# Storing the last half batch of y in five DMAs of spaced rows instead of one

### What does this kernel compute?

```python
# x: (8, 512, 2048) f32; one adapter id for each of the 8 batches
h  = einsum('bnr,bor->bno', einsum('bni,bri->bnr', x, B[ids]), A[ids])   # rank 16
q  = einsum('bi,ki->bk', h.mean(axis=1), Wq)
coeffs = softmax(einsum('bk,ek->be', q, lora_keys) / sqrt(128))          # 8 experts
base   = einsum('bsi,oi->bso', h, W_org)
delta  = einsum('be,bser,ero->bso', coeffs, einsum('bsi,eir->bser', h, lora_down), lora_up)
y = x + base + delta
```

### Which lines change?

The second half of batch 7 was one DMA of 128 rows. It is now five DMAs, all issued after the same wait: the even rows (64), the rows that leave 1 on division by 4 (32), those that leave 3 on division by 8 (16), then those that leave 7 on division by 8, in rows 0 to 63 (8) and in rows 64 to 127 (8). Every DMA adds 16 to the same semaphore, and the final wait is for all of them.

```diff
+        LAST_ROWS = ((0, P, 2), (1, P, 4), (3, P, 8), (7, P // 2, 8), (P // 2 + 7, P, 8))
...
-            for n in range(NB * XH - HALVES, NB * XH):
+            for n in range(NB * XH - HALVES, NB * XH - 1):
                 if n // XH not in WHOLE_Y or n % XH == 0:
                     sp.wait_ge(stored[n % HALVES], 16 * len(range(n % HALVES, n + 1, HALVES)))
+            sp.wait_ge(stored[(NB * XH - 1) % HALVES],
+                       16 * (len(range((NB * XH - 1) % HALVES, NB * XH - 1, HALVES)) + len(LAST_ROWS)))
...
+            def store_last():
+                act.wait_ge(y_added, NB * C // 2)
+                rows = chunks(LAST, HC, HC)
+                out = half_in_dram(y, LAST, 1)
+                for first, end, step in LAST_ROWS:
+                    act.dma_start(out[first:end:step, :],
+                                  rows[first:end:step, :]).then_inc(stored[(NB * XH - 1) % HALVES], 16)
...
             store(LAST, 0)
-            store(LAST, 1)
+            store_last()
```

### Where does the old version spend its time?

One profiled execution on the slowest core, in us unless ns is written; L12 is line 12 of the kernel. 1 busy time (PEld: TensorE's weight loads), 2 busy tenths in 40 slices (PEclk: granted clock), 3 DMA queues, 4 the chain that ended last, 5 costly groups with the idle time before them and its releaser, 6 DMA issues.

```text
span 227.6 us, 2477 instructions
## 1 busy us (share of the span) xinstructions
PE 206.2 (91%) x1088; PEld 74.1 (33%) x1088; DVE 85.0 (37%) x106; ACT 24.7 (11%) x62; POOL 3.0 (1%) x12
## 2 busy tenths in 40 slices
PE   7499999999999999999999999999799998987800
PEld 3155556443434333323232232322222312222200
DVE  2000010000000100148579484894942866554910
ACT  2000020000011000213120121202201300111000
POOL 0000040000000000000000000000000000000000
PEclk9889999999999999999999999999859999799555
DMA  6999999999999999999999999999999999999995
GB/s 221 433 428 441 409 475 420 420 418 464 409 449 400 441 446 403 443 443 441 415 412 420 432 435 428 423 432 429 432 432 419 438 429 429 449 420 449 412 426 245
DMA packets 5626, 95.65 MB, mean 420 GB/s; under 512 B 624, under 2 KB 624, under 8 KB 624
## 3 DMA queue, kind: packets, MB, share of 16 engines
q1 hardware_dynamic: 3456, 60.82, 62.8%
q10 hardware_dynamic: 2160, 34.69, 35.8%
HBM read 61.95 MB, written 33.55 MB: 420 GB/s over the span
## 4 chain that ended last, share of the span: by engine, by line
PE 63%; DMA 21%; DVE 11%; ACT 1%; issue 0%
PE y_ps L223 25%; DVE xs L478 10%; PE bx_ps L262 9%; DMA out_y<-xs 9%; DMA xs<-in_x 8%; PE m_ps L293 8%; PE y_ps L308 8%; PE y_ps L215 7%; DMA head_sb<-in_head 4%; PE m_ps L284 2%; PE y_ps L216 2%; PE bx_ps L269 1%; PE y_ps L244 1%; ACT m_sb L423 1%; DVE g_scaled L468 0%; PE y_ps L235 0%
## 5 line engine op out<-in xcount | busy, mean ns | idle before, releaser
L478 DVE TENSOR_TENSOR xs<-y_ps,xs 128x1024 f32<-128x1024 f32 x64 | 75.1, 1219 | 39.6 <-PE y_ps L308 39.4
L223 PE MATMUL y_ps<-xs,head_sb 128*128 128x512 f32 x128 | 57.5, 598 | 0.0
L308 PE MATMUL y_ps<-xr,m_sb 16*128 16x512 f32 x256 | 46.0, 680 | 2.4 <-ACT m_sb L423 1.4
L262 PE MATMUL bx_ps<-xs,b_sb 128*32 128x512 f32 x256 | 34.1, 635 | 1.6 <-DMA xs<-in_x 1.6
L223 PEld LDWEIGHTS y_ps<-xs,head_sb 128*128 128x128 f32 x128 | 23.5, 190 | 30.9 <-issue 30.9
L293 PE MATMUL m_ps<-up_sb,g_scaled 128*16 128x512 f32 x256 | 30.0, 602 | 0.2 <-DVE g_scaled L468 0.2
L308 PEld LDWEIGHTS y_ps<-xr,m_sb 16*128 16x128 f32 x256 | 14.6, 192 | 28.7 <-DVE xs L478 14.3
L215 PE MATMUL y_ps<-xs,head_sb 128*128 128x512 f32 x32 | 18.0, 647 | 2.9 <-DMA head_sb<-in_head 2.9
L458 DVE TENSOR_REDUCE neg_max<-m_ps 128x1 f32<-128x8 f32 x8 | 1.3, 159 | 40.5 <-PE m_ps L275 40.5
L262 PEld LDWEIGHTS bx_ps<-xs,b_sb 128*32 128x32 f32 x256 | 6.9, 113 | 24.5 <-issue 24.5
L293 PEld LDWEIGHTS m_ps<-up_sb,g_scaled 128*16 128x16 f32 x256 | 7.1, 99 | 22.2 <-issue 21.1
(11 more groups left out here) (34 smaller groups left out, 41.6 us busy)
## 6 DMA issues: line engine op xcount, KB each, us to landing
out_y<-xs ACTq DMA_DIRECT2D x12, 2048.0 KB, 20.1
xs<-in_x SPq DMA_DIRECT2D x4, 4096.0 KB, 24.9
xs<-in_x SPq DMA_DIRECT2D x8, 2048.0 KB, 18.6
xs<-in_w_main SPq DMA_DIRECT2D x4, 2048.0 KB, 26.2
xs<-in_w_main SPq DMA_DIRECT2D x2, 4096.0 KB, 19.9
out_y<-xs ACTq DMA_DIRECT2D x2, 4096.0 KB, 18.8
xs<-in_w_gq SPq DMA_DIRECT2D x4, 1280.0 KB, 12.5
up_sb<-in_up SPq DMA_DIRECT2D x1, 4096.0 KB, 29.8
```

What stands on the lines that cost most here:

```text
L223: mm = nc.tensor.matmul(y_ps[:, j * S:(j + 1) * S], a_sb[:, n, :], w_ring[:, at, j * S:(j + 1) * S], start=(n == 0), stop=(n == C - 1))
L262: mm = nc.tensor.matmul(bx_ps[at:at + TILE, :], b_sb[:, b, c * R:c * R + TILE], chunks(b, c), start=(c < 4), stop=(c >= C - 4))
L308: mm = nc.tensor.matmul(y_ps[:, bank * S:(bank + 1) * S], m_sb[rows, b % 2, i * P:(i + 1) * P], xr[rows, b % 2, :], start=True, stop=True)
L478: nc.vector.tensor_tensor(at, y_ps[:, pair:pair + 2 * S], at, ALU.add).then_inc(y_added, 1)
```

### What were the times without the change?

| | before |
|---|---|
| device time, median of 3 | 229.18 us (229.07 to 229.34) |
| the profiled execution, its own time | 229.4 us |
| its span | 227.6 us |
| PE busy | 206.2 us (91%) |
| DVE busy | 85.0 us (37%) |
| ACT busy | 24.7 us (11%) |
| read from and written to HBM | 61.95 MB and 33.55 MB, 420 GB/s over the span |

### Did it help?

Run time stayed within half a per cent, up by 0.48%.

| | before | changed |
|---|---|---|
| device time, median of 22 runs each | 229.35 us (228.95 to 229.76) | 230.13 us (229.67 to 231.96) |
| ratio to before, 95% interval | | 1.0048 (1.0038 to 1.0058) |
| the profiled execution, its own time | 229.4 us | 229.83 us |
| its span | 227.6 us | 228.0 us |

The kernel became slower: 0.78 us by the medians, about 1.1 us by the ratio. The spread grew too, from 0.8 to 2.3 us. The profiled execution of the changed kernel is one of its quicker ones, so its trace shows less than the typical loss.

What follows compares the result with a forecast made beforehand. The DMA engines were taken to bound the kernel's end. From 229.18 us, less 0.2 for relieved stragglers, plus 0.1 for small packets, the forecast was 229.1 us, range 228.5 to 230.0.

Steps and rivals of the forecast that it cites:

- same: Outcome that the kernel's time stays as before: chance 0.35, against faster 0.32 and slower 0.33.
- The DMA engines bound the end: Kernel's end: compute is over while earlier stores still fill all 16 engines (share 1.01 from 217 to 219 us).
- Issues of 0.34 us, all hidden: Last stores: four more issues of about 0.34 us end at about 218.3 us, some 6 us before the engines run dry.
- 0.1 us for the packets of the semaphore: Last stores: small packets, 16 for each DMA, of four more DMAs cost an estimated 0.1 us.
- An 8-row DMA reaches at most eight engines, and if both reach the same eight these have nine rows: Last two DMAs: after 7 rows on each engine, eight engines would have 9 rows, the others 7; before, each had 8.
- the lowest-numbered eight: Last two DMAs: by the Trainium skill an 8-row DMA uses the lowest-numbered 8 engines; no run so far showed it.
- A row takes 0.62 us: Last stores: at 26 GB/s for each engine a row of 16 KB takes 0.62 us.
- four things that can move the end: With bytes unchanged: issue, small packets, speed of the engines, and how the rows are shared among them.
- The engines that end last are among the relieved ones, a gain of 0.2 us: Kernel's end: stragglers with 7 rows end 0.6 us earlier, loaded engines move from about 225.2 to 225.8: gain 0.2 us.
- the second way: Kernel's end: a straggler among the loaded eight ends one row, 0.62 us, later, for 229.8 us; slower had chance 0.33.

### Why was the prediction wrong?

The change stores the last 128 rows of y in five DMAs (64 rows with a step of 2, 32 with a step of 4, 16 with a step of 8, then 8 and 8) instead of one. It was predicted at 229.1 us, range 228.5 to 230.0, with "same" the likeliest; measured were 230.13 us and a ratio of 1.0048 (1.0038 to 1.0058).

**The main cause.** When the last half batch is split by rows, the time of a row is no longer fixed, and some engines get more rows than others. With all 128 rows in one DMA each row of 16 KB took 0.61 to 0.62 us on its engine, without exception, and every engine had eight. What shows that the choice of rows costs time: two DMAs of 64 rows each, with the same engines and nearly the same issue times, gave a ratio of 1.0116 (1.0096 to 1.0136) with neighbouring rows and 1.0000 (0.9990 to 1.0011) with every second row. Engines that counted as fully busy moved 300 GB/s in the one and 428 (415 at a share of 0.97) in the other, and 70 of 211 rows were drawn out in the one and none in the other.

The change has both effects. In its one recorded execution, 229.83 us and among its quicker ones, the engine that ended last had nine rows, none of them drawn out, and ended 0.45 us later than in the kernel before; four rows of 0.79 to 1.22 us lay on engines that ended at least 0.9 us sooner. With the last 16 rows as one DMA every engine has eight rows, and the ratio stayed at 1.0047 (1.0033 to 1.0062). There the two engines that ended last had five rows of 0.79 to 1.46 us, two of them (1.28 and 1.29 us) at the same time, and ended 1.7 and 1.9 us after the rest. So drawn-out rows alone can cost what the change lost. They are also the likely reason why the change took up to 231.96 us, 2.1 us more than in its recorded execution, but no such execution of the change was recorded, so that part is argued.

Why rows are drawn out is argued too: two engines read rows from the same stretch of partitions at once and slow each other down. The Trainium skill, page "SBUF — State Buffer", section on the DMA port swizzle, states that DMAs reach the 128 partitions through 16 ports, and that rows 0 to 63 lie on eight of them. By its formula the DMAs with a step of 2 or 4 reach all 16 ports, the 16 rows that leave 3 on division by 8 lie on eight, and so do the 16 that leave 7, two rows on each port; 16 engines with one such row each would meet there in pairs. That is an estimate from the page. The neighbouring halves agree: half of their drawn-out rows took 1.24 us or more, about twice 0.61. In the change the four drawn-out rows are, by the chains of records, rows of the 32-row DMA, at a time when other engines were already at the smaller ones; no record says which engine read which row.

**Step by step.**

- "The DMA engines bound the end": right. In the changed kernel's trace compute was over 2.7 us earlier, and the span was still 0.4 us longer.
- "Issues of 0.34 us, all hidden": the size was wrong, the conclusion held. The issues took 0.57 to 1.74 us, 5.9 us together. With five DMAs that each take all 128 rows and a part of the columns (issues of 0.34 and 1.17 to 1.26 us) the kernel took 229.4 us, ratio 1.0005 (0.9996 to 1.0014).
- "0.1 us for the packets of the semaphore": the run by columns allows it; 0.0005 of 229.3 us is 0.1 us, and the interval includes zero.
- "An 8-row DMA reaches at most eight engines, and if both reach the same eight these have nine rows": right, by 48 more small packets in place of 64, and by eight chains of nine rows and eight of seven. That they are the lowest-numbered eight no record shows, as none names an engine.
- "A row takes 0.62 us": this step failed. The speed of the engines was named as one of four things that can move the end, and then taken over unchanged from DMAs of all 128 partitions to DMAs of some of them. Rows took up to 1.22 us in the change and up to 1.46 us with its last 16 rows as one DMA.
- "The engines that end last are among the relieved ones, a gain of 0.2 us": this step failed too. Two ways were seen: a gain of 0.2 us, which went into the sum, or a last engine with a ninth row, for 229.8 us. The prediction said that nothing told them apart, so the choice was a guess. In the recorded execution of the change the second came true: the last landing comes 5.52 us after that of the half batch before it, nine rows of 0.61 us; in the kernel before it was 4.86 us, eight rows. The gain was also too large for its own case. In the kernel before, one engine ended last, only 0.7 us after the next, so a row less for it and one more for that next one would have gained under 0.1 us.

The ninth row is not the whole cause: with it taken away the kernel stayed at 1.0047. A ninth row alone gives about the 229.8 us of the second way, inside the range; what lies above 230.0 us needs something more, and drawn-out rows are the candidate that the other runs show. How the 1.1 us of the change divides between the two over its executions is open.

**Left open.** Rows of SBUF and rows of y in DRAM were chosen together in every run, so the runs do not say on which side rows are slowed down.

### What carries over to other kernels?

Keep all 128 partitions in each DMA between SBUF and DRAM when the DMA engines are the limit; to cut one into pieces, cut the columns (ratio 1.0005 for five pieces) and not the rows (1.0048 spaced, 1.0175 neighbouring). Count the rows of each engine as well: the engine that ends last must not be the one that gets one more. If rows must be split, spread each piece over all partitions: here every second row cost nothing, and neighbouring halves cost 1.2%. And when a DMA-bound stretch is read, divide GB/s by the busy share: a full share says that the engines are occupied, not that they move bytes at their speed.

### What did the runs show of the hardware that was not expected?

- A store of 128 whole rows is issued in 0.34 us. The first of several DMAs in a row took 0.34 us with all partitions (by columns) or with 96 neighbouring rows and 0.52 to 0.57 us with a spaced part or with 64 neighbouring rows. Those right behind it mostly took 1.2 to 1.7 us; behind the 96 rows the four 8-row DMAs took 0.6, 0.5, 1.5 and 3.0 us. With pieces by columns, where no packet was drawn out, the last issue was over at 222.5 us, and it cost no time.
- The semaphore of an 8-row DMA receives eight of its 16 counts from the engines. In the changed kernel 66 updates were recorded for the five DMAs, 64 of them from engines and two single ones at 219.4 and 220.6 us, just behind the two 8-row issues, before their data moved. The Trainium skill, page "DMA: Bandwidth & Descriptors", section on why a DMA increments its semaphore by 16, states that the issuing sequencer writes the missing counts at once, without waiting for data; the trace agrees.
- With 96 neighbouring rows and then eight at a time, a single row of 16 KB took up to 2.86 us, more than four times its 0.61 us.
